# Orders of all engines, PSUM slots and identity products replaced in a two-stage attention and convolution kernel

**Profiler page.** One profiled execution on the slowest core, in us unless ns is written; L12 is line 12 of the kernel. 1 busy time (PEld: TensorE's weight loads), 2 busy tenths in 40 slices (PEclk: granted clock), 3 DMA queues, 4 the chain that ended last, 5 costly groups with the idle time before them and its releaser, 6 DMA issues.

```text
span 831.8 us, 19875 instructions
## 1 busy us (share of the span) xinstructions
PE 754.8 (91%) x8514; PEld 477.2 (57%) x8514; DVE 542.9 (65%) x677; ACT 462.8 (56%) x649; POOL 305.7 (37%) x230
## 2 busy tenths in 40 slices
...
GB/s 58 50 2 3 11 78 1 3 1 2 16 1 31 44 44 2 16 16 15 2 15 37 41 41 2 30 16 1 16 1 30 45 2 16 29 1 1 30 16 44
...
## 3 DMA queue, kind: packets, MB, share of 16 engines
...
## 4 chain that ended last, share of the span: by engine, by line
PE 49%; DVE 22%; issue 12%; POOL 8%; SPq 4%; ACT 3%; DMA 1%; DVEq 0%; ACTq 0%; POOLq 0%
PE ps L591 18%; DVE CT L1193 5%; PE ps L682 5%; DVE QS L1179 5%; PE ps L581 5%; PE ps L668 3%; PE ps L838 3%; PE ps L657 3%; SPq L469 2%; POOL KX L1306 2%; PE ps L828 2%; DVE SC L1123 2%; PE ps L766 2%; POOL KX L1299 1%; PE ps L811 1%
## 5 line engine op out<-in xcount | busy, mean ns | idle before, releaser
L1332 POOL TENSOR_TENSOR SC<-SC,mx 128x768 f32<-128x768 f32 x48 | 79.5, 1657 | 225.7 <-DVE mx L1127 225.7
L591 PE MATMUL ps<-XP,wdw 48*64 48x384 f32 x1728 | 143.8, 483 | 0.9 <-ACT QH L1019 0.8
L1193 DVE SCALAR_TENSOR_TENSOR CT<-TP,vec_sb,CT 112x768 f32<-112x768 f32 x96 | 132.7, 1394 | 1.3
L1179 DVE SCALAR_TENSOR_TENSOR QS<-XP,vec_sb,QS 112x768 f32<-112x768 f32 x96 | 111.5, 1186 | 0.6
L591 PEld LDWEIGHTS ps<-XP,wdw 48*64 48x64 f32 x1728 | 66.4, 133 | 71.7 <-issue 64.6
L1024 ACT ACT_TABLE_LOAD x64 | 82.1, 1283 | 1.1
L682 PEld LDWEIGHTS ps<-vx,PT 128*128 128x128 f32 x576 | 70.4, 202 | 13.4 <-issue 6.3
L838 PEld LDWEIGHTS ps<-ident_sb 128*128 128x128 f32 x534 | 67.4, 204 | 18.2 <-issue 13.9
L1165 DVE TENSOR_TENSOR LV<-LV,XB 112x768 f32<-112x768 f32 x24 | 27.3, 1136 | 77.3 <-ACT LV L972 77.3
L682 PE MATMUL ps<-vx,PT 128*128 128x52 f32 x576 | 73.1, 285 | 3.6 <-ACT PT L923 2.4
L838 PE MATMUL ps<-ident_sb 128*128 128x128 f32 x534 | 74.0, 294 | 1.6 <-DVE XB L1251 0.9
...
## 6 DMA issues: line engine op xcount, KB each, us to landing
...
wln_sb<-in_const_dram SPq DMA_DIRECT2D x6, 9.0 KB
```

What stands on the lines that cost most here:

```text
L591: mm = pe.matmul(slot(job)[half(c, HALF), r * BANK:r * BANK + SPX], w[half(r), tap * HALF:(tap + 1) * HALF], shifted(t, d * CROWS + c * WI ...
L1179: dve.scalar_tensor_tensor(out=rows16(T0[n]), in0=win, scalar=wt, in1=rows16(T0[n]), op0=ALU.mult, op1=ALU.add).then_inc(dwc_step, 1)
L1193: dve.scalar_tensor_tensor(out=ct, in0=win, scalar=wt, in1=ct, op0=ALU.mult, op1=ALU.add).then_inc(lepe_step, 1)
L1332: pool.tensor_tensor(sc, sc, bc_last(mx[:, (u % NSC) * 12:(u % NSC) * 12 + 12], TOK), ALU.subtract).then_inc(sub_ready, 1)
```

**Old kernel.**

| | us |
|---|---|
| median of three executions | 836.62 |
| lowest, highest | 834.96, 836.62 |
| the profiled execution's own time | 833.6 |
| its span in the trace | 831.8 |

**Reference program.**

```python
# block 0: window attention (8x8 windows, 4 heads), then a gated 3x3 convolution
q, k, v = heads(xw @ qkv_w.T + qkv_b)
attn = softmax(q @ k.T / sqrt(12) + bias)
x = x + windows_back((attn @ v) @ proj_w.T + proj_b)
a, b = split(conv1x1(x, w1_w, w1_b), 2)
y = conv3x3(edge_padded(a * sigmoid(b)), w2_w) + w2_b
x = x + leaky_relu(y, 0.2)
# block 1: linear attention with rotary positions, then an MLP
x = x + dwconv3x3(x, cpe1_w, cpe1_b)
y = ln2d(x)
act_res = silu(conv1x1(y, act_proj_w, act_proj_b))
t = silu(dwconv3x3(conv1x1(y, in_proj_w, in_proj_b), dwc_w, dwc_b))
q, k = split(elu(t @ qk_w.T + qk_b) + 1)
z = 1 / (q @ mean(k) + 1e-6)
attn = rope(q) @ (rope(k).T @ t) * z + dwconv3x3(t, lepe_w, lepe_b)
x = x + conv1x1(attn * act_res, out_proj_w, out_proj_b)
x = x + dwconv3x3(x, cpe2_w, cpe2_b)
out = x + conv1x1(gelu(conv1x1(ln2d(x), fc1_w, fc1_b)), fc2_w, fc2_b)
```

**Patch.** All five lists are replaced: every engine's order of jobs, the PSUM slot of every job, and the places and counts of the identity products (267 in 37 places before, 222 in 26 after). The jobs themselves, their instructions and their buffers stay. The semaphore that tells that a strip of the input has landed becomes two, one for each of the two buffers XP, as loads of one pair may now be issued while those of the pair ahead of it are still counted. Of the lists TensorE's and VectorE's are cut to parts and ScalarE's is left out; GpSimd's and SyncE's are whole.

```diff
--- before.py
+++ after.py
@@ -59,140 +59,139 @@
 PE_ORDER = """
-    v.0.0@0 v.0.1@1 s1.0.0@2+8 qk.0.0@3 sc0.0.0@0+11 sc1.0.0@1 qk.0.1@2 sc0.0.1@3+12 tr0.0.0@0+4 sc1.0.1@1
...
-    xc.3.0@1 d0.3.1@3 va.3.0@2 d0.3.2@1 xc.3.1@0 ip.3.0@3 xc.3.2@2 va.3.1@1 f11.2.0@0 ac.3.0@3 va.3.2@2
-    ip.3.1@1+3 ac.3.1@2 ip.3.2@0 f2.2.0@1 f10.2.1@3 f12.2.1@0 f11.2.1@2 ac.3.2@1 f2.2.1@3+5 f10.2.2@2 f12.2.2@0
-    f11.2.2@1 f2.2.2@3+5 kt.3.0@2 vt.3.0@1 q.3.0@0 kv.3.0@3+33 kt.3.1@1 vt.3.1@2 q.3.1@0 kt.3.2@3+17 vt.3.2@2
-    q.3.2@1 kv.3.1@0+4 kv.3.2@2+27 kp.3.0@3+6 kk.3.0@0+4 dn.3.0@1 dn.3.1@2 dn.3.2@3 at.3.0@0 at.3.1@1 at.3.2@0
-    op.3.0@2+8 op.3.1@3+6 d3.3.0@1+26 op.3.2@0 xc2.3.0@2+1 va2.3.0@3+4 f10.3.0@1+11 f11.3.0@0 d3.3.1@2 d3.3.2@3
-    xc2.3.1@1 f12.3.0@0 xc2.3.2@2 va2.3.1@3 f2.3.0@1 va2.3.2@0 f10.3.1@2+7 f12.3.1@1 f11.3.1@3 f2.3.1@0+10
-    f10.3.2@2 f12.3.2@3 f11.3.2@1 f2.3.2@0+5
+    qk.0.0@0 v.0.0@1 v.0.1@2 s1.0.0@3 sc0.0.0@0 sc1.0.0@1 qk.0.1@3 sc0.0.1@2+14 tr0.0.0@0 sc1.0.1@1 tr1.0.0@3
...
+    av.3.4@0 cv.3.0@3 tr0.3.5@1 ot.3.4@2 tr1.3.5@0 f2.1.1@3 f12.1.2@1 f11.1.2@2 pj.3.4@0 f10.1.2@3 vt.2.0@1
+    av.3.5@0 kt.2.0@2 w1.3.4@3 ot.3.5@1 f2.1.2@0 pj.3.5@1 q.2.0@3 ac.2.0@2 vt.2.1@1 cv.3.1@0 kv.2.0@1 vt.2.2@3
+    q.2.1@2 q.2.2@0 kt.2.1@3 w1.3.5@1 kt.2.2@2 d0.3.0@0 cv.3.2@3 kv.2.1@1 xc.3.0@2 kv.2.2@0 va.3.0@3 ac.2.1@1
+    ac.2.2@2 kp.2.0@0 kk.2.0@0 dn.2.0@3 dn.2.1@1 at.2.0@0 at.2.1@2 at.2.2@3 dn.2.2@0 d0.3.1@1 op.2.0@2 op.2.1@0
+    xc.3.1@3 d0.3.2@1 va.3.1@2 ip.3.0@0 xc.3.2@3 d3.2.0@1 op.2.2@2 ip.3.1@0 xc2.2.0@3 va.3.2@1 ac.3.0@2
+    va2.2.0@0 ac.3.1@3 ip.3.2@1+5 d3.2.1@0 f12.2.0@2 f11.2.0@3 f10.2.0@1 d3.2.2@0 vt.3.0@2 kt.3.0@3 xc2.2.1@1
+    xc2.2.2@0 f2.2.0@2 va2.2.1@1 va2.2.2@0 ac.3.2@3 vt.3.1@2 kt.3.1@3 kv.3.0@1+4 f12.2.1@2 f11.2.1@0 f10.2.1@3
+    vt.3.2@1 kt.3.2@0 f2.2.1@1+3 f12.2.2@2 f11.2.2@3 kv.3.1@0 f10.2.2@2 f2.2.2@1+5 q.3.0@3 q.3.1@2 kv.3.2@1
+    q.3.2@0 kp.3.0@3+21 kk.3.0@2+7 dn.3.0@0 dn.3.1@1 dn.3.2@3 at.3.0@2+23 at.3.1@0+6 at.3.2@2+12 op.3.0@1+4
+    op.3.1@0+4 d3.3.0@3+31 op.3.2@2 xc2.3.0@1+2 va2.3.0@0+4 f12.3.0@3+14 f11.3.0@2 d3.3.1@1 d3.3.2@0 xc2.3.1@3
+    f10.3.0@2 xc2.3.2@1 va2.3.1@0 f2.3.0@3 va2.3.2@2 f12.3.1@1+9 f11.3.1@3 f10.3.1@0 f2.3.1@2+12 f12.3.2@1
+    f11.3.2@3 f10.3.2@0 f2.3.2@2+6
...
 DVE_ORDER = """
...
-    c28.1.2 am.1.2 oz.1.2 g.2.5 yn2.1.0 qb.3.0 sb0.3.0 yn2.1.1 yn2.1.2 sb1.3.0 qb.3.1 sb0.3.1 yn.2.0 yn.2.1
-    c10.2.0 c11.2.0 c12.2.0 ob.3.0 c13.2.0 yn.2.2 c14.2.0 c15.2.0 x1.3.0 c16.2.0 c10.2.1 c17.2.0 c11.2.1 c18.2.0
-    o.1.0 c12.2.1 c10.2.2 c13.2.1 sb1.3.1 qb.3.2 o.1.1 c14.2.1 c11.2.2 c15.2.1 sb0.3.2 c16.2.1 c12.2.2 sb1.3.2
-    ko.2.0 c17.2.1 qb.3.3 c18.2.1 g.3.0 o.1.2 c13.2.2 sb0.3.3 qo.2.0 ob.3.1 c14.2.2 ko.2.1 c15.2.2 ks.2.0
-    c16.2.2 x1.3.1 c17.2.2 c20.2.0 ob.3.2 c18.2.2 ks.2.1 c21.2.0 x1.3.2 sb1.3.3 qb.3.4 c22.2.0 qo.2.1 c23.2.0
-    ko.2.2 c24.2.0 qo.2.2 g.3.1 g.3.2 sb0.3.4 qb.3.5 sb1.3.4 c25.2.0 ob.3.3 ks.2.2 sb0.3.5 kp.2.0 c26.2.0
-    c20.2.1 c27.2.0 c21.2.1 c28.2.0 x1.3.3 c22.2.1 sb1.3.5 kk.2.0 c23.2.1 c24.2.1 c25.2.1 ob.3.4 az.2.0 c26.2.1
-    am.2.0 x1.3.4 az.2.1 c27.2.1 c28.2.1 am.2.1 az.2.2 ob.3.5 oz.2.0 c20.2.2 g.3.3 g.3.4 c21.2.2 x1.3.5 oz.2.1
-    c22.2.2 c23.2.2 c24.2.2 c25.2.2 c26.2.2 c27.2.2 g.3.5 c28.2.2 am.2.2 oz.2.2 yn2.2.0 yn2.2.1 yn2.2.2 yn.3.0
-    yn.3.1 yn.3.2 c10.3.0 c11.3.0 c12.3.0 o.2.0 c13.3.0 c10.3.1 c14.3.0 c10.3.2 c15.3.0 c11.3.1 c16.3.0 c12.3.1
...
+    yn2.1.0 ob.2.5 yn2.1.1 yn2.1.2 qb.3.0 o.1.0 x1.2.5 sb0.3.0 sb1.3.0 g.2.5 qb.3.1 ob.3.0 sb0.3.1 yn.2.0 x1.3.0
+    qb.3.2 sb1.3.1 sb0.3.2 sb1.3.2 yn.2.1 ob.3.1 qb.3.3 x1.3.1 g.3.0 ob.3.2 sb0.3.3 qb.3.4 x1.3.2 sb1.3.3
+    sb0.3.4 sb1.3.4 qb.3.5 yn.2.2 ob.3.3 sb0.3.5 c10.2.0 x1.3.3 c11.2.0 sb1.3.5 c12.2.0 g.3.1 g.3.2 c13.2.0
+    c10.2.1 g.3.3 c14.2.0 c11.2.1 c15.2.0 ob.3.4 c16.2.0 c12.2.1 c17.2.0 c13.2.1 c18.2.0 c14.2.1 c10.2.2 c15.2.1
+    o.1.1 c11.2.2 x1.3.4 c16.2.1 c12.2.2 c17.2.1 c13.2.2 ob.3.5 c14.2.2 c18.2.1 c15.2.2 g.3.4 ko.2.0 x1.3.5
+    o.1.2 c16.2.2 qo.2.0 c17.2.2 c20.2.0 c18.2.2 c21.2.0 c20.2.1 c22.2.0 ks.2.0 c23.2.0 qo.2.1 qo.2.2 ko.2.1
+    g.3.5 c24.2.0 ko.2.2 c25.2.0 c21.2.1 c26.2.0 c22.2.1 c27.2.0 c23.2.1 c28.2.0 c24.2.1 ks.2.1 c25.2.1 c26.2.1
+    ks.2.2 c27.2.1 kp.2.0 c28.2.1 yn.3.0 kk.2.0 az.2.0 am.2.0 az.2.1 am.2.1 az.2.2 oz.2.0 oz.2.1 c20.2.2 c21.2.2
+    c22.2.2 c23.2.2 c24.2.2 c25.2.2 c26.2.2 c27.2.2 c28.2.2 yn.3.1 am.2.2 oz.2.2 c10.3.0 c11.3.0 c12.3.0 yn.3.2
+    c13.3.0 yn2.2.0 c14.3.0 c15.3.0 c16.3.0 c10.3.1 c17.3.0 c11.3.1 c18.3.0 c12.3.1 c10.3.2 c13.3.1 c11.3.2
...
 POOL_ORDER = """
-    su0.0.0 su1.0.0 su0.0.1 su1.0.1 su0.0.2 su1.0.2 su0.0.3 su1.0.3 su0.0.4 su1.0.4 su0.0.5 su1.0.5 x2.0.0
-    x2.0.1 x2.0.2 su0.1.0 su1.1.0 su0.1.1 su1.1.1 su0.1.2 su1.1.2 su0.1.3 su1.1.3 kr.0.0 qc.0.0 qs.0.0 su0.1.4
-    su1.1.4 su0.1.5 su1.1.5 kr.0.1 kr.0.2 qc.0.1 qc.0.2 qs.0.1 qs.0.2 ym.0.0 ym.0.1 ym.0.2 x2.1.0 x2.1.1 su0.2.0
-    x2.1.2 su1.2.0 su0.2.1 su1.2.1 su0.2.2 su1.2.2 su0.2.3 kr.1.0 su1.2.3 su0.2.4 kr.1.1 su1.2.4 su0.2.5 kr.1.2
-    qc.1.0 qc.1.1 qc.1.2 su1.2.5 qs.1.0 qs.1.1 qs.1.2 ym.1.0 ym.1.1 ym.1.2 x2.2.0 x2.2.1 su0.3.0 x2.2.2 su1.3.0
-    su0.3.1 su1.3.1 su0.3.2 su1.3.2 kr.2.0 su0.3.3 qc.2.0 kr.2.1 qs.2.0 su1.3.3 qc.2.1 kr.2.2 qc.2.2 su0.3.4
-    qs.2.1 su1.3.4 qs.2.2 su0.3.5 su1.3.5 ym.2.0 ym.2.1 ym.2.2 x2.3.0 x2.3.1 x2.3.2 kr.3.0 qc.3.0 qs.3.0 kr.3.1
-    qc.3.1 kr.3.2 qc.3.2 qs.3.1 qs.3.2 ym.3.0 ym.3.1 ym.3.2
+    su0.0.0 su1.0.0 su0.0.1 su1.0.1 su0.0.2 su1.0.2 su0.0.3 su1.0.3 su0.0.4 su1.0.4 x2.0.0 su0.0.5 su1.0.5
+    su0.1.0 x2.0.1 su1.1.0 x2.0.2 su0.1.1 su1.1.1 su0.1.2 su1.1.2 su0.1.3 su1.1.3 su0.1.4 su1.1.4 su0.1.5
+    su1.1.5 qs.0.0 kr.0.0 x2.1.0 qc.0.0 x2.1.1 kr.0.1 kr.0.2 qs.0.1 qs.0.2 x2.1.2 qc.0.1 qc.0.2 ym.0.0 ym.0.1
+    ym.0.2 kr.1.0 kr.1.1 su0.2.0 su1.2.0 su0.2.1 kr.1.2 su1.2.1 qs.1.0 qs.1.1 qs.1.2 qc.1.0 su0.2.2 qc.1.1
+    su1.2.2 qc.1.2 su0.2.3 ym.1.0 ym.1.1 su1.2.3 su0.2.4 su1.2.4 ym.1.2 x2.2.0 su0.2.5 su1.2.5 x2.2.1 su0.3.0
+    su1.3.0 x2.2.2 su0.3.1 su1.3.1 su0.3.2 su1.3.2 su0.3.3 su1.3.3 su0.3.4 su1.3.4 su0.3.5 su1.3.5 x2.3.0 kr.2.0
+    qs.2.0 qc.2.0 x2.3.1 qs.2.1 kr.2.1 kr.2.2 qs.2.2 qc.2.1 qc.2.2 x2.3.2 ym.2.0 ym.2.1 ym.2.2 kr.3.0 kr.3.1
+    kr.3.2 qs.3.0 qs.3.1 qs.3.2 qc.3.0 qc.3.1 qc.3.2 ym.3.0 ym.3.1 ym.3.2
 """
 
 SP_ORDER = """
-    py.0.0 ld.1.0 ld.1.1 py.0.1 ld.1.2 ld.1.3 py.0.2 ld.1.4 ld.1.5 py.1.0 pz.0.0 pz.0.1 pz.0.2 ld.2.0 ld.2.1
-    py.1.1 ld.2.2 ld.2.3 py.1.2 ld.2.4 ld.2.5 st.0.0 st.0.1 st.0.2 py.2.0 pz.1.0 pz.1.1 pz.1.2 ld.3.0 ld.3.1
-    py.2.1 ld.3.2 ld.3.3 py.2.2 ld.3.4 ld.3.5 st.1.0 st.1.1 st.1.2 py.3.0 pz.2.0 pz.2.1 pz.2.2 py.3.1 py.3.2
+    ld.1.0 ld.1.1 ld.1.2 ld.1.3 ld.1.4 ld.1.5 py.0.0 py.0.1 py.0.2 py.1.0 py.1.1 py.1.2 pz.0.0 pz.0.1 pz.0.2
+    ld.2.0 ld.2.1 ld.2.2 ld.2.3 ld.2.4 ld.2.5 st.0.0 st.0.1 st.0.2 pz.1.0 pz.1.1 py.2.0 pz.1.2 ld.3.0 ld.3.1
+    ld.3.2 ld.3.3 ld.3.4 ld.3.5 py.2.1 st.1.0 py.2.2 py.3.0 st.1.1 st.1.2 py.3.1 py.3.2 pz.2.0 pz.2.1 pz.2.2
     st.2.0 st.2.1 st.2.2 pz.3.0 pz.3.1 pz.3.2 st.3.0 st.3.1 st.3.2
 """
 
@@ -342,7 +341,7 @@
         setup_dve = sem("setup_dve")
         setup_pool = sem("setup_pool")
         zeroed = sem("zeroed")
-        x_loaded = [sem(f"x_loaded{s}") for s in range(STRIPS)]
+        x_loaded = [[sem(f"x_loaded{j}_{s}") for s in range(STRIPS)] for j in range(2)]
         y_placed = [sem(f"y_placed{d}") for d in range(CH)]
         z_placed = [sem(f"z_placed{d}") for d in range(CH)]
         stored = [sem(f"stored{d}") for d in range(CH)]
@@ -457,7 +456,7 @@
                 for b in range(2):
                     sp.dma_start(strip(XP[i % 2], s, K1)[half(b)],
                                  xp[i][b][:, s * SPX:(s + 1) * SPX].rearrange("p (y x) -> p y x", x=W))\
-                      .then_inc(x_loaded[s], 16)
+                      .then_inc(x_loaded[i % 2][s], 16)
 
             def load_a(dst, src):
                 sp.dma_start(dst, src, allow_slow_non_contiguous=True).then_inc(loaded_a, 16)
@@ -627,7 +626,7 @@
                     mm.then_inc(fill(job), 1)
                 elif name == "qk":
                     xs = strip(XP[i % 2], n, K1).rearrange("p y (w x) -> p w y x", w=NW)
-                    pe.wait_ge(x_loaded[n], i * 32 + 32)
+                    pe.wait_ge(x_loaded[i % 2][n], i // 2 * 32 + 32)
                     wait_slot(pe, job)
                     for m in range(2):
                         for r in range(2):
@@ -889,7 +888,7 @@
                 if name == "xw":
                     dst = XW[n % 2].rearrange("p (w y x) -> p y w x", w=NW, y=WIN)
                     src = strip(XP[i % 2], n).rearrange("p y (w x) -> p y w x", w=NW)
-                    act.wait_ge(x_loaded[n], i * 32 + 32)
+                    act.wait_ge(x_loaded[i % 2][n], i // 2 * 32 + 32)
                     if ks >= 2:
                         wait_filled(act, ("v", (ks - 2) // STRIPS, (ks - 2) % STRIPS))
                     act.activation(dst, src, ACT.Copy).then_inc(windows_ready, 1)
```

(52 more changed lines are left out.)

117 lines of the change are left out of this document (44 added, 73 removed).

**After the run.** Faster: a run takes 4.4% less time than it did.

The new kernel took 799.63 us (median of four, 797.02 to 804.81) against 836.62 (834.96 to 839.4 in the runs beside it); the ratio is 0.956, 95% interval 0.950 to 0.962. Its span in the trace is 795.0 us against 831.8, so 36.8 us are to be found.

A forecast was written before the change was run, and what follows sets the result against it. The prediction took packing as the limit: TensorE busy 754.8 of 831.8 us, 151 us without useful work. It booked about 7 of 12 us from fewer identity products, nothing for tail or semaphores: likeliest 829 us, range 814 to 844.

The forecast's parts named there:

- TensorE's lost time, 151 us, as the pool to win from: TensorE, whole kernel: about 681 us of 831.8 is needed work, 151 us had nothing useful to do; better packing could pay.
- Fewer identity products ahead of kv.3.0, priced at 12 us, 7 of them booked: TensorE ahead of kv.3.0: count falls from 98 to 55, 43 x 0.28 = 12 us; half to two thirds booked, about 7.
- Nothing for the tail, since it holds 169 products against 167: From kv.3.0 on: the end still waits for tap chains and GpSimd's rotations, 716 to 764 us; no gain booked.
- Pair 2's tap chains leave pair 3's attention and come behind it, beside pair 3's own: VectorE, pairs 2 and 3: better mixing, chains run where TensorE was filled with identity products; no separate size given.
- The strongest way to slower: pair 2's chains queue on VectorE ahead of pair 3's and delay them: VectorE, pair 3's first chain delayed 15 us with only 7 won before: near 845 us; slower overall given 0.31.
- At the start loads set the pace whatever the order: Kernel start: some identity products dropped ahead of kv.3.0 stood there, so not all of the 12 us was booked.
- The doubled semaphores bring nothing: Input load semaphores: doubling them only lets loads be issued earlier; nothing booked.

The follow-up runs named there:

- new start alone: Old kernel with the jobs the new kernel had begun within its first 60 us in the new order, the rest in the old: 837.91 us, ratio 1.002.

**Why the prediction had the direction and missed the size.**

The prediction said 829 us, 814 to 844; it was 799.6. The main cause of the measured gain is that the last pair's first tap chain on VectorE starts 48.6 us sooner, at 646.1 instead of 694.7 us, while the tail behind that start grows by 11.8 us only, from 137.1 to 148.9; the difference is the 36.8 us by which the span fell. Part of the 48.6 us is work put elsewhere: 19 us of TensorE's needed work, pair 2's last stages, moved from ahead of that start to behind it. All eight kernels whose traces were read fit the same picture: whatever was changed ahead, the end came 137 to 138 us (once 143) after the chain's start in the five with the old tail order and 148 to 150 us in the three with the new one. The one at 143 had the same number of instructions in its tail as the others with the old order, at a granted clock of 0.93 where they had 0.96.

The early start takes the new order both ahead of the tail and in it. Pair 3's attention has to be done early, at 560 instead of 629 us, which the lists up to 610 us bring about; and behind it pair 3's d0.3.1 (the first convolution of its block 1, which the taps need) and its last y transfer (block 0's result, which d0.3.1 needs) have to stand ahead of pair 2's second convolution and MLP. With the new lists up to 610 us and the old tail the kernel took 832.4 us; with the old lists up to 630 us and the new tail it took 847.5; with both new 799.6, and with both old 836.6. Were the two parts independent, the new tail's +10.9 (847.5 - 836.6) and the new front's -4.2 (832.4 - 836.6) would give 843. What links them is the fixed order of each list: in the kernel with the old tail pair 3's y transfer sat in SyncE's queue behind pair 2's z transfers (the result of pair 2's second attention) until 649.5 us, and d0.3.1 on TensorE behind pair 2's second convolution until 671.4, so a lead of 64 us in the attention (pair 3's last x1 at 565 us) shrank to 2 us at the chain. Cut earlier, at 450 to 455 us, the two parts are linked as well: the new late part behind the old early one took 837.3 us, the new early part ahead of the old late one 826.3, where both together took 799.6.

Point by point:

- **TensorE's lost time, 151 us, as the pool to win from.** The account was right. The pool fell to 119.6 us, 24.2 us of the fall ahead of the last pair's chain and 7.2 behind it. But it does not say how much an order wins from it: the end hangs on when that chain starts, and the prediction took the fewer identity products as the measure.
- **Fewer identity products ahead of kv.3.0, priced at 12 us, 7 of them booked.** Wrong as a cause. With all 98 of them taken out of the old kernel it took 836.6 us, the same as before (ratio 1.003, 0.999 to 1.007). They stand in waits, and the fall of their count is a sign of fewer waits, not a saving. As this was the only gain in the sum, that the kernel came out faster, as forecast, is no credit to the sum.
- **Nothing for the tail, since it holds 169 products against 167.** This is the step that failed: an earlier start of the last pair's tail had no term in the sum, and its inside was compared by the count of identity products. The inside did not stay as it was, it became 11.8 us longer; the start moved by 48.6.
- **Pair 2's tap chains leave pair 3's attention and come behind it, beside pair 3's own.** Half of them leave it: 47 of the 54 taps began within it before, 24 do now. None stands beside pair 3's own; all are listed ahead of its first. The move was named as what could pay and had no price but the filling. By it and what follows it alone (old lists until 450 us, new behind) pair 3's attention ended 28 us sooner and the kernel took 837.3 us; with the lead of the lists ahead it ends 69 us sooner. A quarter to a third of the gain sits in the early half by itself: the new lists until 455 us with the old order behind took 826.3 us (ratio 0.985). In the new kernel pair 1's rotations began at 312 instead of 359 us.
- **The strongest way to slower: pair 2's chains queue on VectorE ahead of pair 3's and delay them.** It didn't happen: pair 3's first chain started 48.6 us sooner. VectorE had room: in the old kernel it was busy 32.2 of the 85 us from 610 to 695, in the new one 68.3.
- **At the start loads set the pace whatever the order.** Wrong as to the start, harmless as to the end. VectorE stood 13.96 us at one job that waited for the last weights, between two jobs that needed none of them. With that job alone moved the kernel took 831.4 us (ratio 0.994). With the whole new start alone pair 0's first strip was through its attention 15.1 us sooner, so the order did set the pace there, and the kernel took 837.9.
- **The doubled semaphores bring nothing.** Nothing speaks against it: the kernels with the new start alone and the new late part alone had them and took 837.9 and 837.3 us. They were not varied by themselves.

What stays open: of the old tail's two delays, SyncE's queue and TensorE's order, neither was undone by itself. In the new lists y can't be put behind z, as each would wait for the other (pair 2's op.2.0, which z needs, comes behind d0.3.1 on TensorE there, and d0.3.1 needs that y). The other way, y ahead of z in the kernel with the old tail, was not run. Its trace suggests that it would not move d0.3.1: pair 3's last addition of block 0 was done at 655.6 us there, and TensorE came to d0.3.1 only at 671.4. The PSUM slots were not varied by themselves. What in the early half gave its 9 to 13 us, and why the late order alone gave nothing, was not taken apart.

The Trainium skill says in "Perfetto Trace Analysis", section "Tensor Engine Instruction (MATMUL, LD_WEIGHTS)", that ScalarE, VectorE and GpSimd are strict FIFO. The old kernel's trace agrees for VectorE: the job that waited 13.96 us, until 41.5 us, held back scores of pair 0 whose products TensorE had done by 33.3 us.
